# A transformer kernel's first attention stage: the order of VectorE's masked keys, copies written as maxima, and a bias added by TensorE

## The chip, the cores and the metric

The kernel runs on one NeuronCore of a Trainium2 chip. A core has five instruction streams that run beside each other and wait for each other by semaphores: TensorE (PE, matmuls and transposes into PSUM), VectorE (DVE), ScalarE (ACT), GpSimd (POOL) and SyncE (SP, which issues the DMAs here). The metric is the device time of one execution in microseconds, lower is better.

## The reference

The input x has 8 batches of 128 tokens with 128 features. Four layers follow each other, each added to x: a cross attention with 16 heads of width 8, a mixture of experts, a second cross attention and a small graph of six attention nodes. Only the first concerns the change:

```
q = layernorm(x) @ Wq.T + bq;  k = ctx @ Wk.T + bk;  v = ctx @ Wv.T + bv     # 16 heads of 8
scores = q k^T * 8**-0.5 + attn_mask;  scores[pad] = -inf
scores = scores + fside + fside                     # (8, 16, 128, 128), one array added twice
out = softmax(scores) v                             # heads joined to 128 features
x = x + out @ Wo.T + bo
```

## The kernel before

The first stage goes over the batches one by one. Every engine has a function `attn0(t)` and calls it for turns t = 0 to 10; in a turn the engine does a part of several batches. `t.before(k)` is batch t-k, or nothing where there is none. `cur` is batch t, for which keys and biases are prepared; `front` is batch t-1, whose scores and exponentials are computed; `back` is batch t-2, whose probabilities are turned by TensorE; `done` is batch t-3, whose values are weighted and projected. The order within a turn is written out by hand on each engine, and each engine works strictly in that order.

The heads are 8 wide, so the scores of one head are made by a matmul with all 128 features of q against keys in which the features of the other heads are set to zero. These are the masked keys `km`, 16 copies of a batch's keys times the columns of `head0`. VectorE makes the first eight heads (line 1155), GpSimd the other eight (line 373). A batch's scores come in four quarters of four heads.

- VectorE, per turn: the maxima of quarters 0 and 1 of `front` (line 1118, an addition of the biases with a maximum, four instructions a quarter); `ctxn` of `done` (1129); the reciprocal `rden` of the softmax's sums of `back` (1133); a copy of the first turned probabilities from PSUM (1108); the copy of `rden` into `rrow`, each of the 16 numbers repeated 8 times (1136); `x_all` of `done` as the projection plus `xbo` (1141); the copy of the values into `v_spread`, 8 columns for each head with zeros between (1148); quarter 2 of the maxima; the masked keys of `cur` (1155); another copy of turned probabilities; quarter 3 of the maxima.
- ScalarE, per turn: the exponentials of `front` by quarters, with their sums (line 900), each quarter behind VectorE's maxima of it; between them two copies of turned probabilities (895) and `r_bc` (920).
- TensorE, per turn: quarters 0 and 1 of the scores of `front` (543), the weighting of the values of `done` (568), two transposes of four heads of `back` (552), the projection of `done` (579), quarter 2, the other transposes, in later turns a small matmul on a bias of the last layer (529), the transpose of `rrow` (591), quarter 3. Scores need VectorE's `km` for quarters 0 and 1, and GpSimd's for quarters 2 and 3.
- GpSimd, per turn: `km` of `cur` (373), behind TensorE's quarter 3 of the batch two before; `xbo`, that is x plus the output's bias, of `back` (399); `am`, half the attention mask plus padding (381); and `am` added to the two halves of fside (387), each 128 x 1024.

SP loads fside of batch b into one of three buffers as ScalarE's exponentials of batch b-3 free it. Behind the stage stand, on all engines, the experts and second attention, and then the nodes.

Of the kernel before, what the change touches and what calls it, by code (L numbers as in the profile page):

```python
# [79 lines left out]
def xattn_ffn_kernel(nc, x_h, ctxT_h, fside_h, mask_h, wa_h, wb_h, wc_h, wd_h, cols_h, rows_h, out_h):  # L80
    ctx = ExitStack()
    with ctx:
# [87 lines left out]
        rrow = sb("rrow", [T, 2, E])  # L170
        r_bc = sb("r_bc", [E, 2, T])
        ctxn = sb("ctxn", [E, 2, T])
        xbo = sb("xbo", [T, 2, E])


        gate = pad_all[:, 4:8, :].rearrange("p b t -> p (b t)")
# [49 lines left out]
        for name in """zeroed ident_ready const_ready v_zeroed iota_ready passed half_am_ready pad_ready x_stats x_mv  # L226
            a_veps a_rstd a_xn a_xnT_ps a_xnT a_proj_ps a_bk a_k a_q a_v a_v_ps a_am a_bias a_vs
            a_km_dve a_km_pool a_s_ps a_nmax a_exp a_rden a_rrow a_pT_ps a_pT_act a_pT_dve a_r_ps
            a_r a_pv_ps a_ctxn a_o_ps a_x a_xbo kv_ps kv l_stats l_mv l_veps l_rstd l_nmr l_xn
            b_veps b_rstd b_nmr b_xn b_xnT_ps b_xnT b_gate_ps b_h_ps b_relu b_h2 b_gmax b_gsub  # L230
            b_gexp b_gsum b_top b_idx b_idxf b_gden b_rgden b_sel b_comb b_y_ps b_ym b_add b_x_ps
            b_x c_xnT_ps c_xnT c_q_ps c_q c_pr0 c_pr1 c_sc c_m c_sub c_exp c_l c_rl c_ev0 c_ev1 c_ev
            c_ctx_ps c_ctx c_ctxT_ps c_ctxT c_o_ps c_x n_xnT_ps n_xnT f_w_ps f_scl f_w f_wres f_wo
            f_b_ps f_bias f_bres f_bout half_ready k_ps kn d_proj_ps d_qk d_v d_km d_s_ps d_max d_exp d_rden
            d_pn d_pT_ps d_pT_act d_pT_dve d_pv_ps d_ctxn d_o_ps d_node e_T_ps e_fin
            e_veps e_rstd e_g e_xb e_out out_done""".split():
            s[name] = sem(name)
# [95 lines left out]
        def _(pool):  # L333
# [34 lines left out]
            def attn0(t):  # L368
                def mask_keys(b):

                    pool.wait_ge(s["a_k"], 2)
                    pool.wait_ge(s["a_s_ps"], 4 * b.n + 4)
                    pool.tensor_tensor(km[:, b.p, 8:16, :],
                                       kT_all[:, b.n, :].unsqueeze(1).to_broadcast([E, 8, T]),
                                       head0[:, 8:16].unsqueeze(2).to_broadcast([E, 8, T]),
                                       ALU.mult).then_inc(s["a_km_pool"], 1)

                def biases(b):

                    pool.wait_ge(s["a_bias"], 2 * b.n + 2)  # L380
                    pool.tensor_tensor(am[:, b.p, :], half_am[:, :], pad_all[:, b.n, :],
                                       ALU.add).then_inc(s["a_am"], 1)
                    pool.wait_ge(s["a_am"], b.n + 1)
                    for half in range(2):
                        pool.wait_ge(fs_landed[b.n % FS][half], 16 * (b.n // FS + 1))
                        heads = fs[:, b.n % FS, 8 * half:8 * half + 8, :]
                        pool.tensor_tensor(heads, heads, am[:, b.p, :].unsqueeze(1).to_broadcast([T, 8, T]),  # L387
                                           ALU.add).then_inc(s["a_bias"], 1)

                cur = t.before(0)  # L390
                starts = t.reg is None and t.off == 0
                if starts:
                    biases(cur)
                if cur is not None:
                    mask_keys(cur)
                if (b := t.before(2)) is not None:
                    pool.wait_ge(s["a_x"], b.n + 1)
                    pool.wait_ge(ld["rows"], 16)
                    pool.tensor_tensor(xbo[:, b.p, :], x_all[:, b.n, :], bo_row, ALU.add).then_inc(s["a_xbo"], 1)
                if cur is not None and not starts:  # L400
                    biases(cur)

# [91 lines left out]
        def _(pe):  # L494
# [38 lines left out]
            def attn0(t):  # L533
                front, back, done = t.before(1), t.before(2), t.before(3)

                def scores(b, k):

                    if k == 0:
                        pe.wait_ge(s["a_km_dve"], b.n + 1)
                    if k == 2:  # L540
                        pe.wait_ge(s["a_km_pool"], b.n + 1)
                    pe.wait_ge(s["a_nmax"], 4 * b.n + k + 1)
                    pe.matmul(ps[:, k, :], qT_all[:, b.n, :], km[:, b.p, 4 * k:4 * k + 4, :],  # L543
                              start=True, stop=True).then_inc(s["a_s_ps"], 1)

                def turn(b, k):

                    pe.wait_ge(s["a_exp"], 4 * b.n + k + 1)

                    pe.wait_ge(s["a_pT_dve" if k % 2 == 0 else "a_pT_act"], 2 * b.n + k // 2 + 2)  # L550
                    for h in range(4):
                        last = pe.transpose(ps[:, 4 + k % 2, 128 * h:128 * h + 128], prob[:, b.p, 4 * k + h, :],
                                            ident[:, :])
                    last.then_inc(s["a_pT_ps"], 1)

                if front is not None:
                    scores(front, 0)
                    scores(front, 1)
                if done is not None:
                    b = done  # L560

                    pe.wait_ge(s["a_vs"], b.n + 1)
                    pe.wait_ge(s["a_pT_dve"], 2 * b.n + 4)
                    pe.wait_ge(s["a_pT_act"], 2 * b.n + 4)
                    pe.wait_ge(s["a_x"], b.n + 2)
                    for u in range(4):
                        for j in range(4):
                            last = pe.matmul(ps[32 * j:32 * j + 32, 7, 0:128],
                                             v_spread[:, b.p, 128 * u + 32 * j:128 * u + 32 * j + 32],
                                             probT[:, 4 * j + u, :], start=(u == 0), stop=(u == 3))  # L570
                    last.then_inc(s["a_pv_ps"], 1)
                if back is not None:
                    turn(back, 0)
                    turn(back, 1)
                if t.n == NB + 1:
                    experts_start()
                if done is not None:
                    pe.wait_ge(s["a_ctxn"], done.n + 1)
                    pe.matmul(ps[:, 7, 128:256], ctxn[:, done.p, :], wa[:, 3, :],
                              start=True, stop=True).then_inc(s["a_o_ps"], 1)  # L580
                if front is not None:
                    scores(front, 2)
                if back is not None:
                    turn(back, 2)
                    turn(back, 3)

                    pe.wait_ge(s["a_rrow"], back.n + 1)
                    pe.wait_ge(s["a_r"], back.n + 1)
                    if back.n >= 2:
                        fold_bias(back.n - 2)  # L590
                    pe.transpose(ps[:, 6, 0:128], rrow[:, back.p, :], ident[:, :]).then_inc(s["a_r_ps"], 1)
                if front is not None:
                    scores(front, 3)
# [480 lines left out]
        def _(dve):  # L1074
# [27 lines left out]
            def attn0(t):  # L1102
# [28 lines left out]
                if back is not None:  # L1131
# [1 line left out]
                    dve.reciprocal(rden[:, back.p, :], den[:, back.p, :]).then_inc(s["a_rden"], 1)  # L1133
                    turned(back, 0)
                    dve.wait_ge(s["a_rden"], back.n + 2)
                    dve.tensor_copy(rrow[:, back.p, :].rearrange("p (h d) -> p h d", d=D0),
                                    rden[:, back.p, :].unsqueeze(2).to_broadcast([T, H0, D0])).then_inc(s["a_rrow"], 1)
                if done is not None:
                    dve.wait_ge(s["a_o_ps"], done.n + 1)
                    dve.wait_ge(s["a_xbo"], done.n + 1)  # L1140
                    dve.tensor_tensor(x_all[:, done.n, :], ps[:, 7, 128:256], xbo[:, done.p, :],
                                      ALU.add).then_inc(s["a_x"], 1)
                if front is not None:

                    b = front
                    if b.reg is not None or b.off >= 1:
                        dve.wait_ge(s["a_pv_ps"], b.n)
                    dve.tensor_copy(spread0(v_spread[:, b.p, :]),
                                    v_all[:, b.n, :].rearrange("p (j v d) -> p v j d", v=4, d=D0)).then_inc(s["a_vs"], 1)
                    neg_scores(front, 2)  # L1150
                if (b := t.before(0)) is not None:

                    dve.wait_ge(s["a_k"], 2)
# [2 lines left out]
                                      kT_all[:, b.n, :].unsqueeze(1).to_broadcast([E, 8, T]),  # L1156
                                      head0[:, 0:8].unsqueeze(2).to_broadcast([E, 8, T]),
                                      ALU.mult).then_inc(s["a_km_dve"], 1)
                if back is not None:
                    turned(back, 2)  # L1160
                if front is not None:
# [386 lines left out]
```

## Time and profile before

| | us |
|---|---|
| three runs, median | 424.22 (422.55 to 424.89) |
| the profiled execution | 426.15 |
| its span, from the first to the last instruction | 424.4 |
| VectorE busy in the span | 328.2 (77%) |
| TensorE busy in the span | 350.6 (83%) |
| GpSimd busy in the span | 273.2 (64%) |

Busy times are sums over the whole span, and the stages differ: the first attention runs to about 114 us. An instruction that waits inside itself for a resource counts as busy. The granted clock of TensorE is given as a share of 2.4 GHz.

### The profile page before, as it was taken

How to read it: one execution, taken by the hardware profiler on the slowest of the kernel's cores; microseconds unless marked ns; L12 is line 12 of the kernel's file. 1: busy time of each engine (PE TensorE's matmuls, PEld its weight loads, DVE VectorE, ACT ScalarE, POOL GpSimd, SP SyncE). 2: the span in 40 equal slices, each digit the busy share in tenths (PEclk: the TensorE clock that was granted, in tenths of full speed). 3: DMA queues.
4: the chain of work that ended last, by engine and by line, in shares of the span. 5: the costliest groups of instructions: out<-in, count | busy, mean ns of one | idle time of the engine just before them, and what ended most of it. 6: DMA issues, size and time to landing. Idle time of an engine off the chain costs nothing.

```text
span 424.4 us, 10411 instructions
## 1 busy us (share of the span) xinstructions
PE 350.6 (83%) x3304; PEld 269.6 (64%) x3304; DVE 328.2 (77%) x1072; ACT 290.6 (68%) x1241; POOL 273.2 (64%) x229
## 2 busy tenths in 40 slices
PE   3558696978998787999856889999999999999871
PEld 1324363646897677888734567777777777777650
DVE  4779988897483697787766478888888888888975
ACT  2158786776416543555522699999999999999950
POOL 7958969540003767788762267777777777676763
PEclk9699997969999999999966889999999999999996
DMA  7906555500000000000000000000000000000000
GB/s 280 426 9 198 151 155 147 149 0 2 2 2 0 0 2 2 0 2 3 0 0 2 1 3 2 2 2 2 2 2 2 2 2 2 2 2 5 7 21 26
DMA packets 10902, 17.15 MB, mean 40 GB/s; under 512 B 736, under 2 KB 8032, under 8 KB 10720
## 3 DMA queue, kind: packets, MB, share of 16 engines
q1 hardware_dynamic: 10848, 16.49, 11.9%
q8 instruction: 27, 0.44, 0.4%
q14 instruction: 27, 0.22, 0.2%
HBM read 15.96 MB, written 0.52 MB: 39 GB/s over the span
## 4 chain that ended last, share of the span: by engine, by line
PE 38%; POOL 4%; issue 3%; DVE 3%; ACT 2%; DVEq 0%; POOLq 0%
PE ps L781 11%; PE ps L799 7%; PE ps L854 6%; PE ps L834 3%; PE ps L837 2%; PE ps L823 2%; PE ps L825 2%; POOL big_c L464 2%; ACT big_c L1048 1%; PE ps L836 1%; PE ps L661 1%; POOL rstd_a L482 1%; POOL big_a L424 1%; DVE big_c L1393 0%; PE ps L712 0%
## 5 line engine op out<-in xcount | busy, mean ns | idle before, releaser
L1048 ACT ACTIVATE big_c<-ps,nmax 128x128 f32<-128x128 f32 x384 | 137.0, 385 | 4.1 <-DVE nmax L1429 3.8
L464 POOL TENSOR_TENSOR big_c<-big_c,rden 128x1024 f32<-128x1024 f32 x48 | 91.1, 1898 | 28.8 <-DVE rden L1442 28.8
L1048 ACT ACTIVATION_READ_ACCUMULATOR big_c<-ps,nmax 128x1 f32 x384 | 85.9, 224 | 0.0
L1429 DVE TENSOR_REDUCE nmax<-ps 128x2 f32<-128x256 f32 x144 | 66.3, 489 | 2.1 <-PE ps L799 1.9
L900 ACT ACTIVATE big_c<-big_a,nmax 128x128 f32<-128x128 f32 x128 | 49.6, 390 | 16.0 <-DVE nmax L1118 15.6
L781 PE MATMUL ps<-ident,big_c 128*128 128x128 f32 x384 | 52.0, 279 | 5.9 <-ACT big_c L1048 1.7
L781 PEld LDWEIGHTS ps<-ident,big_c 128*128 128x128 f32 x384 | 41.8, 142 | 17.7 <-issue 14.9
L543 PE MATMUL ps<-big_b,nodesT 128*128 128x512 f32 x64 | 35.9, 676 | 15.5 <-DVE big_b L1155 15.5
L799 PE MATMUL ps<-big_b,big_a 32*128 32x256 f32 x384 | 34.5, 426 | 5.0 <-issue 2.3
L387 POOL TENSOR_TENSOR big_a<-big_a,am 128x1024 f32<-128x1024 f32 x16 | 37.4, 2364 | 0.6
L1118 DVE CUSTOM_DVE_ANT_0 big_a<-ps,big_a 128x128 f32<-128x128 f32 x128 | 29.0, 284 | 7.0 <-PE ps L543 7.0
L1457 DVE TENSOR_SCALAR nodesT<-ps,bias_out 128x128 f32<-128x128 f32 x48 | 16.8, 350 | 22.7 <-PE ps L837 21.0
L645 PE MATMUL ps<-nodesT,wb 128*128 128x128 f32 x256 | 32.6, 276 | 1.3 <-ACT big_c L943 1.3
L1449 DVE COPY big_d<-ps 128x512 f32<-128x512 f32 x48 | 32.6, 678 | 0.2 <-PE ps L781 0.2
L680 PE MATMUL ps<-wb,big_b 128*128 128x128 f32 x256 | 32.3, 275 | 0.0
L1060 ACT ACTIVATE big_d<-ps 128x512 f32<-128x512 f32 x48 | 29.2, 609 | 4.2 <-PE ps L781 4.2
L645 PEld LDWEIGHTS ps<-nodesT,wb 128*128 128x128 f32 x256 | 30.7, 193 | 1.5 <-ACT big_c L943 1.5
L854 PE MATMUL ps<-big_d,v 128*32 128x128 f32 x768 | 30.9, 279 | 0.5 <-DVE big_d L1449 0.4
L943 ACT ACTIVATE big_c<-ps 128x512 f32<-128x512 f32 x32 | 18.9, 589 | 17.2 <-PE ps L645 17.2
L680 PEld LDWEIGHTS ps<-wb,big_b 128*128 128x128 f32 x256 | 30.4, 192 | 0.0
L543 PEld LDWEIGHTS ps<-big_b,nodesT 128*128 128x128 f32 x64 | 11.6, 210 | 27.8 <-DVE big_b L1155 21.9
L854 PEld LDWEIGHTS ps<-big_d,v 128*32 128x32 f32 x768 | 18.1, 109 | 15.9 <-issue 14.9
(186 smaller groups left out, 831.5 us busy)
## 6 DMA issues: line engine op xcount, KB each, us to landing
big_a<-in_fside SPq DMA_DIRECT2D x16, 512.0 KB, 4.7
wd<-in_wd SPq DMA_DIRECT2D x6, 512.0 KB, 5.7
wb<-in_wb SPq DMA_DIRECT2D x1, 2052.0 KB, 14.9
x_all<-in_x SPq DMA_DIRECT2D x1, 512.0 KB, 3.5
ctxT<-in_ctxT SPq DMA_DIRECT2D x1, 512.0 KB, 4.4
rows<-in_rows SPq DMA_DIRECT2D x1, 512.0 KB, 5.9
out<-wb SPq DMA_DIRECT2D x8, 64.0 KB, 1.6
wa<-in_wa SPq DMA_DIRECT2D x1, 320.0 KB, 5.4
```

Of the source, the lines that this page charges most:

```text
L387: pool.tensor_tensor(heads, heads, am[:, b.p, :].unsqueeze(1).to_broadcast([T, 8, T]), ALU.add).then_inc(s["a_bias"], 1)
L464: pool.tensor_tensor(p3[:, i % 3, :, :], p3[:, i % 3, :, :], rden3[:, i % 2, :].unsqueeze(2).to_broadcast([T, H3, T]), ALU.mult).then_inc( ...
L543: pe.matmul(ps[:, k, :], qT_all[:, b.n, :], km[:, b.p, 4 * k:4 * k + 4, :], start=True, stop=True).then_inc(s["a_s_ps"], 1)
L645: last = pe.matmul(ps[:, k % 2, 128 * m:128 * m + 128], w1[:, 4 * k + m, :], xnT_b[:, b, :], start=True, stop=True)
L680: last = pe.matmul(ps[:, 4 + e // 4, 128 * (e % 4):128 * (e % 4) + 128], h2[:, b % 2, j, :], w2[:, j, :], start=(j % 2 == 0), stop=(j % 2 ...
L781: last = pe.transpose(ps[:, 2 * first_pair(i) + k, 128 * h:128 * h + 128], p3[:, i % 3, 4 * k + h, :], ident[:, :])
L799: pe.matmul(ps[:, bank, 0:256], qk[32 * j:32 * j + 32, b, 0, :], km3[32 * j:32 * j + 32, i % 3, :, :], start=True, stop=True).then_inc(s[" ...
L854: last = pe.matmul(ps[32 * j:32 * j + 32, 7, 0:128], v3[:, b, 128 * u + 32 * j:128 * u + 32 * j + 32], p3T[:, 2 * j + u, :], start=(u == 0 ...
L900: last = act.activation(prob[:, b.p, h, :], fs[:, b.n % FS, h, :], ACT.Exp, scale=-1.0, bias=nmax[:, b.p, h:h + 1], accum_out=den[:, b.p, ...
L1048: act.activation(p3[:, i % 3, 4 * k + h, :], ps[:, bank, col:col + 128], ACT.Exp, bias=nmax3[:, i % 2, 4 * k + h:4 * k + h + 1], accum_out ...
L1429: dve.tensor_reduce(nmax3[:, i % 2, 2 * first:2 * first + 2 * tiles].rearrange("p (j h) -> p j h", h=2), ps[:, bank:bank + tiles, 0:256].r ...
L1449: dve.tensor_copy(p3T[:, 0:4, :].rearrange("p h t -> p (h t)"), ps[:, 2 * first_pair(i), :]).then_inc(s["d_pT_dve"], 1)
```

## The change

Four edits, all in `attn0`. VectorE's copies into `rrow` and `v_spread` become maxima over an added axis of one element, which give the same numbers. VectorE's masked keys stand ahead of the copy into `v_spread` and of quarter 2 of the maxima, no longer behind them. GpSimd makes no `xbo`; instead TensorE adds a second matmul, the identity times a row of the bias, onto the projection in PSUM, and VectorE adds that to `x_all` in place.

```
 GpSimd
-                if (b := t.before(2)) is not None:
-                    pool.wait_ge(s["a_x"], b.n + 1)
-                    pool.wait_ge(ld["rows"], 16)
-                    pool.tensor_tensor(xbo[:, b.p, :], x_all[:, b.n, :], bo_row, ALU.add).then_inc(s["a_xbo"], 1)
 TensorE
                     pe.wait_ge(s["a_ctxn"], done.n + 1)
-                    pe.matmul(ps[:, 7, 128:256], ctxn[:, done.p, :], wa[:, 3, :],
-                              start=True, stop=True).then_inc(s["a_o_ps"], 1)
+                    pe.wait_ge(ld["rows"], 16)
+                    pe.matmul(ps[:, 7, 128:256], ctxn[:, done.p, :], wa[:, 3, :], start=True, stop=False)
+                    pe.matmul(ps[:, 7, 128:256], ident[:, :], bo_row, start=False,
+                              stop=True).then_inc(s["a_o_ps"], 1)
 VectorE
-                    dve.tensor_copy(rrow[:, back.p, :].rearrange("p (h d) -> p h d", d=D0),
-                                    rden[:, back.p, :].unsqueeze(2).to_broadcast([T, H0, D0])).then_inc(s["a_rrow"], 1)
+                    wide = rden[:, back.p, :].unsqueeze(2).to_broadcast([T, H0, D0])
+                    dve.tensor_reduce(rrow[:, back.p, :].rearrange("p (h d) -> p h d", d=D0), wide.unsqueeze(3),
+                                      AX_X, ALU.max).then_inc(s["a_rrow"], 1)
                 if done is not None:
                     dve.wait_ge(s["a_o_ps"], done.n + 1)
-                    dve.wait_ge(s["a_xbo"], done.n + 1)
-                    dve.tensor_tensor(x_all[:, done.n, :], ps[:, 7, 128:256], xbo[:, done.p, :],
+                    dve.tensor_tensor(x_all[:, done.n, :], ps[:, 7, 128:256], x_all[:, done.n, :],
                                       ALU.add).then_inc(s["a_x"], 1)
-                if front is not None:
-                    b = front
-                    if b.reg is not None or b.off >= 1:
-                        dve.wait_ge(s["a_pv_ps"], b.n)
-                    dve.tensor_copy(spread0(v_spread[:, b.p, :]),
-                                    v_all[:, b.n, :].rearrange("p (j v d) -> p v j d", v=4, d=D0)).then_inc(s["a_vs"], 1)
-                    neg_scores(front, 2)
                 if (b := t.before(0)) is not None:
...
                                       head0[:, 0:8].unsqueeze(2).to_broadcast([E, 8, T]),
                                       ALU.mult).then_inc(s["a_km_dve"], 1)
+                if front is not None:
+                    b = front
+                    if b.reg is not None or b.off >= 1:
+                        dve.wait_ge(s["a_pv_ps"], b.n)
+                    values = v_all[:, b.n, :].rearrange("p (j v d) -> p v j d", v=4, d=D0)
+                    dve.tensor_reduce(spread0(v_spread[:, b.p, :]), values.unsqueeze(4), AX_X,
+                                      ALU.max).then_inc(s["a_vs"], 1)
+                    neg_scores(front, 2)
                 if back is not None:
                     turned(back, 2)
```

## Rows read from the trace of the kernel before

**Rows 1.** Busy us and instructions by engine in turn 5, granted clock, DMA.
```profile
60.60:72.30 11.70, 8.49 (x66) 5.28 (x65) 10.76 (x42) 8.30 (x40) 11.54 (x9) 0.84 0.52 150
```

**Rows 2.** Waits of the first stage: waiter, releaser, total us, times, longest.
```profile
PE ps L543 <- DVE big_b L1155: 15.5, 6, 3.3
ACT big_c L900 <- DVE nmax L1118: 15.6, 14, 4.1
POOL big_b L373 <- PE ps L543: 15.2, 4, 5.0
```

**Rows 3.** Three VectorE lines: ns shortest/median/longest, first and last start, form.
```profile
L1148 DVE COPY v_spread<-nodesT x8: 211/219/2199, 28.5 to 97.4; 128x128 f32<-128x128 f32 x8
L1136 DVE COPY rrow<-rden x8: 216/530/1782, 36.1 to 106.3; 128x128 f32<-128x128 f32 x8
L1155 DVE TENSOR_TENSOR big_b<-nodesT,head x8: 1212/1624/2709, 23.3 to 88.7; 128x1024 f32<-128x1024 f32 x8
```

**Rows 4.** VectorE's timeline in turn 5: start, duration, line, operation.
```profile
63.53 1.32 DVE L1136 COPY rrow<-rden 128x128 f32<-128x128 f32 x1
64.78 0.28 DVE L1141 TENSOR_TENSOR x_all<-ps,xbo 128x128 f32<-128x128 f32 x1
64.98 2.20 DVE L1148 COPY v_spread<-nodesT 128x128 f32<-128x128 f32 x1
67.10 0.28 DVE L1118 CUSTOM_DVE_ANT_0 big_a<-ps,big_a 128x128 f32<-128x128 f32 x1
...
67.94 2.09 DVE L1155 TENSOR_TENSOR big_b<-nodesT,head 128x1024 f32<-128x1024 f32 x1
```

**Rows 5.** GpSimd's timeline in turns 5 and 6.
```profile
62.39 4.70 POOL L387 TENSOR_TENSOR big_a<-big_a,am 128x1024 f32<-128x1024 f32 x2
67.03 1.92 POOL L373 TENSOR_TENSOR big_b<-nodesT,head 128x1024 f32<-128x1024 f32 x1
68.89 1.45 POOL L399 TENSOR_TENSOR xbo<-x_all,rows 128x128 f32<-128x128 f32 x1
70.30 0.45 POOL L381 TENSOR_TENSOR am<-half_am,pad_all 128x128 f32<-128x128 f32 x1
70.83 4.67 POOL L387 TENSOR_TENSOR big_a<-big_a,am 128x1024 f32<-128x1024 f32 x2
```

**Rows 6.** ScalarE's timeline around the ends of turns 2, 4, 5, 8.
```profile
42.60 0.39 ACT L900 ACTIVATE big_c<-big_a,nmax 128x128 f32<-128x128 f32 x1
...
61.90 0.39 ACT L900 ACTIVATE big_c<-big_a,nmax 128x128 f32<-128x128 f32 x1
...
68.05 0.40 ACT L900 ACTIVATE big_c<-big_a,nmax 128x128 f32<-128x128 f32 x1 [2.12 <-DVE nmax L1118]
...
69.61 0.57 ACT L895 ACTIVATE big_d<-ps 128x512 f32<-128x512 f32 x1
70.08 0.26 ACT L920 ACTIVATE r_bc<-ps 128x128 f32<-128x128 f32 x1
...
102.69 0.39 ACT L900 ACTIVATE big_c<-big_a,nmax 128x128 f32<-128x128 f32 x1
...
104.07 0.60 ACT L933 ACTIVATE nodesT<-ps 128x512 f32<-128x512 f32 x1 [0.90 <-PE ps L629]
```

**Rows 7.** TensorE's timeline in turns 3, 5 and 6 (each matmul is two passes).
```profile
45.93 1.02 PE L543 MATMUL ps<-big_b,nodesT 128*128 128x512 f32 x2
...
63.16 0.39 PE L579 MATMUL ps<-wa,ctxn 128*128 128x128 f32 x2
...
65.85 1.02 PE L543 MATMUL ps<-big_b,nodesT 128*128 128x512 f32 x2
70.08 3.78 PE L543 MATMUL ps<-big_b,nodesT 128*128 128x512 f32 x4 [3.21 <-DVE big_b L1155]
```

**Rows 8.** Second stage's timeline: a VectorE sum beside a GpSimd product.
```profile
174.15 2.22 POOL L424 TENSOR_TENSOR big_a<-q,kv_all 128x512 f32<-128x512 f32 x1 [0.22 <-DVE q L1330]
175.07 0.68 DVE L1302 TENSOR_REDUCE l<-big_a 128x64 f32<-128x512 f32 x1
```

More of the change, by code:

```diff
@@ L172, in xattn_ffn_kernel @@
         ctxn = sb("ctxn", [E, 2, T])
-        xbo = sb("xbo", [T, 2, E])
         gate = pad_all[:, 4:8, :].rearrange("p b t -> p (b t)")
@@ L228, in xattn_ffn_kernel @@
             a_km_dve a_km_pool a_s_ps a_nmax a_exp a_rden a_rrow a_pT_ps a_pT_act a_pT_dve a_r_ps
-            a_r a_pv_ps a_ctxn a_o_ps a_x a_xbo kv_ps kv l_stats l_mv l_veps l_rstd l_nmr l_xn
+            a_r a_pv_ps a_ctxn a_o_ps a_x kv_ps kv l_stats l_mv l_veps l_rstd l_nmr l_xn
             b_veps b_rstd b_nmr b_xn b_xnT_ps b_xnT b_gate_ps b_h_ps b_relu b_h2 b_gmax b_gsub
```

## The prediction

> **What bounds the kernel now.** I read the page's slices first, to find the stage, then the busy times by stretch, the waits of the first stage, and last the timelines of its engines, turn by turn, because the chain of waits, followed back from the end, stops short of this stage. In the stretch of turn 5 no engine is full by work alone: 11.7 us, of which TensorE is busy 8.5, VectorE 10.8, ScalarE 8.3 and GpSimd 11.5 [rows 1]. VectorE's 10.8 is mostly waiting inside instructions. The waits say the same from outside: TensorE waited 15.5 us for VectorE's masked keys and ScalarE 15.6 us for VectorE's maxima, while GpSimd waited 15.2 us for TensorE's scores [rows 2].
>
> The durations say what VectorE waits for. The copy into v_spread takes from 0.21 to 2.20 us, the one into rrow 0.22 to 1.78, the masked keys 1.21 to 2.71, each always of one shape [rows 3]. Lay the timeline of turn 5 beside GpSimd's. GpSimd's two bias adds run from 62.39 to 67.09, 2.35 each [rows 5]. The copy into rrow starts at 63.53 and ends at 64.85, just after the first add. The one into v_spread starts at 64.98 and ends at 67.18, just after the second. The masked keys start at 67.94 and end at 70.03, 1.08 after GpSimd's masked keys (67.03 + 1.92 = 68.95) [rows 4, 5]. So these three can't run beside a GpSimd instruction; the one that is second waits to the end of the first. It goes the other way too: xbo, 0.46 alone, takes 1.45 at 68.89 because VectorE's keys hold it off. VectorE, waiting, gets its turn between two GpSimd instructions.
>
> My mark of a turn is the start of its last exponential on ScalarE: 42.60 in turn 2, 61.90 in turn 4, 102.69 in turn 8 [rows 6]. That is 60.1 us for six turns, 10.0 each.
>
> **The change part by part.** *The two copies become maxima.* The trace has no maximum over one element. The nearest row is a sum of 512 elements of SBUF to 64 results: 0.68 us, and it lies wholly inside a GpSimd instruction of two inputs (174.15 to 176.37) without being longer [rows 8]. So such an instruction does not wait for GpSimd. The Trainium skill, "SBUF — State Buffer", section "Who interferes with whom", has it as a rule that on trn2 tensor_reduce never contends with GpSimd, whereas copies in a two-port mode do; this trace agrees, 0.68 inside a GpSimd instruction. If the maxima took the port like copies, the rrow maximum would inherit the keys' wait, the keys would follow it, and some 0.35 us per turn would be lost, over five turns 1.8, which from the sum below makes 417. For the price: 0.68/512 per element gives 0.17 plus a start, about as the 128x128 addition (0.28, and 0.20 from start to start [rows 4]); 0.68/64 per result gives 1.37. The lower bound is a free copy, 0.21 long [rows 3]. I take the addition's 0.28, 0.20 from start to start: the element rate is the same, and the results of the nearest row came without a visible cost each. Saved in turn 5: 1.1 us at rrow, 2.0 at v_spread.
>
> *The masked keys ahead of the spread.* Their request moves from behind a quarter of maxima (0.84, 67.10 to 67.94) and the spread to right behind the addition to x_all. In turn 5 that would be: mark 61.90, rrow at 63.53 (mark + 1.63), x_all 0.15 later, keys at mark + 2.0. There the bias adds are running, always: the keys still wait. The saving is not that the wait goes, but that three waits become one.
>
> *GpSimd.* It loses xbo: 0.46 of its turn, or 1.45. What is left: masked keys 1.86, am 0.53, the adds 4.67, together 7.06 [rows 5]. Nothing else sits behind xbo but am and the adds, which come earlier; xbo's wait for x_all at the end of the stage goes as well.
>
> *TensorE* gets a second matmul on the output's sum. The pair of passes of the first takes 0.39 [rows 7], so 0 to 0.39 for each of eight; in turns 2 to 8 it lies in TensorE's free time ahead of the third quarter of scores. In turns 9 and 10 VectorE waits for exactly this result, and I charge 0.2 each, 0.4. If the cover went in every turn it would be at most 8 x 0.39 = 3.1. VectorE's addition now reads x_all instead of xbo, in the same form: nothing. TensorE's new wait for the load of rows costs nothing, since VectorE passes the same wait ahead of the stage. No DMA is moved; by the code SP's loads follow ScalarE's exponentials and come earlier with them.
>
> **The new turn.** Follow the loop from one mark:
> 1. TensorE ends the last scores of the next turn 4.97 after the mark (61.90 to 66.87) and GpSimd's keys start at 67.03: mark + 5.13. In turn 3, with no bias fold on TensorE, it is 46.95 + 0.15, that is mark + 4.5 [rows 5, 6, 7].
> 2. GpSimd's turn without xbo: 7.06. VectorE's keys request some two microseconds after the next mark, which falls in the second add, and start at its end.
> 3. Keys 1.08; spread 0.20; 0.95 from the quarter of maxima to the third quarter of exponentials (67.10 to 68.05); 2.03 to the r_bc copy (70.08), 0.25 for it and three exponentials of 0.39, 1.17: together 5.68 to the mark two turns on [rows 4, 6].
>
> Two turns: 5.13 + 7.06 + 5.68 = 17.87, 8.93 each, where before they took 20.0. The keys' own wait is about 1.4 in each. ScalarE would need four quarters of 4 x 0.39, two copies of 0.47 (69.61 to 70.08) and 0.25 [rows 6]: 7.4, so it is not the bound, nor is VectorE.
>
> From 42.60 (turns 1 and 2 I leave as they are: the keys of turn 1 gain, those of turn 2 meet the adds): turn 4 at 42.6 + 4.5 + 7.06 + 5.68 = 59.8; turn 6 at 77.7; turn 7 at 86.6. Turn 8 has no keys and no GpSimd in the way: between ScalarE's 7.4 and 8.93, I take 7.6, mark 94.2. Its exponentials end at 94.7, and ScalarE's next work, which began at 104.07 [rows 6], can begin at 94.8: 9.3 earlier, and everything behind moves with it, as the stages behind wait for nothing but this stage's results. Less 0.4 for TensorE: 8.9. The profiled execution took 426.15 (span 424.4), so 417.2 in its terms; it was 0.5% above the median of the three runs, 424.22, from which 8.9 gives **415.3**.
>
> **The rivals.** *The gap between the adds.* If the request comes before the first add has ended (a turn under 7.9 does it), the keys slip in there, and GpSimd's own sum becomes the turn: 7.06 + 1.08 = 8.14. Five turns save 4.0 more: 411.3. For it: rrow did get through there at 64.8. Against it: the request at mark + 2.0 is a microsecond late for it by my loop.
>
> *Dear maxima.* At 1.37 each the one of the spread adds 1.17 to step 3, 0.6 per turn over five turns, and turn 8, without a wait to hide the other, 2.3: 420.5.
>
> *The slower side: TensorE's clock.* TensorE was granted 0.84 of its speed in turn 5 [rows 1]: behind an idle of 3.21 us it fell, and two quarters of scores took 3.78, 0.95 a pass, against 0.51 at 65.85 [rows 7]: the lower level, 1.2 GHz, against 2.4. At full clock I estimate a turn's TensorE work as 8.5 less half of the 2.2 us of slow scores in that stretch, 7.4. My loop leaves it idle some 1 us at a time, so the clock should stay up. If it fell anyway for more than four tenths of this work (7.4 x (1 + 0.85 x 0.41) = 10.0), TensorE would set the turn and the kernel would be slower; at half, 10.5, it gives 427.5. "TensorE: Matmul & The Clock Gate" in the Trainium skill, Part 1, says that the throttled state is the default and activity releases it; the trace agrees in that the fall came behind idleness, 3.21 us.
>
> *Given back.* The later stages could hold an anchor that doesn't move: 424. Against it: the loads are released by this stage's exponentials, and nothing else in the code holds the later stages to a time.
>
> **How the numbers follow.** The loop as told 0.62 (its own range 412.5 to 418, from 1 us either way on turns 1 and 8 and from the copies' bounds), the gap 0.12, dear maxima 0.10, the clock 0.09, given back 0.07. Faster by over 0.5% (2.1 us, about what a measurement here can tell): 0.84; within it 0.07; slower 0.09. The range reaches over the first three: 410.5 to 421.
>
> **What would show it.** Right: rrow and v_spread writes at one duration near 0.3 us in every turn; the masked keys longer than 1.21 in nearly every turn and ending 1.1 after a bias add; marks some 8.9 apart; the granted clock near 1 up to turn 8; the second stage as long as before and starting 9 us earlier. Wrong: maxima over 1 us, or long exactly when GpSimd runs; keys that start between the two adds (the faster rival); idle times of TensorE over 2 us with slow scores behind them; a stretch after 115 us that is longer.

## The result, and the profile after

The changed kernel takes 420.14 us in the median of 22 runs (415.36 to 422.62), the kernel before 425.18 (419.75 to 429.22): ratio 0.9883, 95% interval 0.9852 to 0.9913, 5.0 us less. The forecast was 8.9 less; the measured time lies in its range and on its side, with a little over half of the gain. Ratios here and below leave out executions more than 1.5% above the fastest of the same kernel (two of e1's six, three of e5's six), so that a ratio need not be the quotient of the medians beside it. The profiled execution has a span of 418.7 us against 424.4 and a granted clock of 0.954 against 0.939.

The marks (starts of the last exponential of a turn, read from ScalarE's timelines) say where the 5.7 us between the two spans come from:

| kernel | mark 1 | 2 | 3 | 4 | 5 | 6 | 7 | 8 | 2 to 8 |
|---|---|---|---|---|---|---|---|---|---|
| before | 34.30 | 42.60 | 52.88 | 61.90 | 72.67 | 82.81 | 92.58 | 102.69 | 60.1 |
| after | 35.48 | 44.13 | 53.41 | 61.44 | 71.07 | 79.09 | 88.73 | 96.53 | 52.4 |

The six turns became 7.7 us shorter; the head came out 1.5 longer; and behind mark 8 another 0.4 was lost (the second of GpSimd's powers in the experts' norm starts 5.7 earlier than before, 120.29 against 126.01, where the mark is 6.2 earlier). Together 5.7.

Three VectorE lines of the changed kernel, in ns shortest/median/longest, to be laid beside [rows 3]:

```profile
L1156 DVE TENSOR_REDUCE v_spread<-nodesT x8: 272/274/280, 31.6 to 91.1; 128x128 f32<-128x128 f32 x8
L1136 DVE TENSOR_REDUCE rrow<-rden x8: 269/275/278, 36.7 to 100.1; 128x128 f32<-128x128 f32 x8
L1146 DVE TENSOR_TENSOR big_b<-nodesT,head x8: 1224/2299/3389, 26.1 to 80.9; 128x1024 f32<-128x1024 f32 x8
```

Both maxima have one duration whatever GpSimd does. The masked keys have become longer: their median went from 1.62 to 2.30 us, the longest from 2.71 to 3.39. VectorE's and GpSimd's timelines of the changed kernel in turns 4 and 5 show on what they wait; to be read against [rows 4, 5]:

```profile
55.25 1.77 DVE L1146 TENSOR_TENSOR big_b<-nodesT,head 128x1024 f32<-128x1024 f32 x1
56.95 0.27 DVE L1156 TENSOR_REDUCE v_spread<-nodesT 128x128 f32<-128x128 f32 x1
...
63.27 3.38 DVE L1146 TENSOR_TENSOR big_b<-nodesT,head 128x1024 f32<-128x1024 f32 x1
66.58 0.27 DVE L1156 TENSOR_REDUCE v_spread<-nodesT 128x128 f32<-128x128 f32 x1
```
```profile
51.24 4.69 POOL L386 TENSOR_TENSOR big_a<-big_a,am 128x1024 f32<-128x1024 f32 x2
58.48 1.90 POOL L372 TENSOR_TENSOR big_b<-nodesT,head 128x1024 f32<-128x1024 f32 x1 [2.54 <-PE ps L538]
60.33 0.46 POOL L380 TENSOR_TENSOR am<-half_am,pad_all 128x128 f32<-128x128 f32 x1
60.87 4.70 POOL L386 TENSOR_TENSOR big_a<-big_a,am 128x1024 f32<-128x1024 f32 x2
```

The adds of turn 4 end at 51.24 + 4.69 = 55.93 and the keys, asked for at 55.25, end 1.09 later, at 57.02. In turn 5 the first add ends at 60.87 + 2.35 = 63.22. The keys come at 63.27, 0.05 too late, and wait for the second add (65.57): 3.38 in place of 1.21. The waits between engines, as in [rows 2]:

```profile
POOL big_b L372 <- PE ps L538: 15.9, 6, 7.0
ACT big_c L898 <- DVE nmax L1116: 12.1, 7, 3.2
PE ps L538 <- DVE big_b L1146: 3.6, 5, 1.6
```

TensorE hardly waits for the keys now (3.6 us, before 15.5), because they come early in VectorE's turn; ScalarE still waits 12.1 us for maxima. GpSimd still waits 15.9 for scores: it is not full. TensorE's clock stays up as well: granted 1.00 in every turn from mark 2 to mark 8, where before it was 0.81 to 0.93. The stretch of [rows 1], here granted 1.00 instead of 0.84:

```profile
60.60:72.30 11.70, 9.93 (x110) 6.90 (x106) 10.76 (x49) 9.45 (x48) 10.61 (x7) 1.00 0.45 141
```

### The profile page after: what moved, and what is told of

Read it like the earlier page. It is cut to its first block, busy times and chain, and to the rows that moved or that the text cites. A ratio compares the mean times of both kernels' runs of the same rounds, so it can differ in the third digit from the quotient of the medians.

```text
span 418.7 us, 10427 instructions
## 1 busy us (share of the span) xinstructions
PE 348.8 (83%) x3320; PEld 270.7 (65%) x3320; DVE 325.4 (78%) x1072; ACT 289.5 (69%) x1241; POOL 266.9 (64%) x221
## 4 chain that ended last, share of the span: by engine, by line
PE 38%; POOL 4%; issue 3%; DVE 3%; ACT 2%; DVEq 0%; POOLq 0%
PE ps L779 11%; PE ps L797 7%; PE ps L852 6%; PE ps L832 3%; PE ps L835 2%; PE ps L821 2%; PE ps L823 2%; POOL big_c L459 2%; ACT big_c L1046 1%; PE ps L834 1%; PE ps L659 1%; POOL rstd_a L477 1%; POOL big_a L419 1%; DVE big_c L1393 0%; PE ps L710 0%
## 5 line engine op out<-in xcount | busy, mean ns | idle before, releaser
L898 ACT ACTIVATE big_c<-big_a,nmax 128x128 f32<-128x128 f32 x128 | 49.5, 391 | 12.3 <-DVE nmax L1116 12.1
L538 PE MATMUL ps<-big_b,nodesT 128*128 128x512 f32 x64 | 32.8, 629 | 3.6 <-DVE big_b L1146 3.6
L941 ACT ACTIVATE big_c<-ps 128x512 f32<-128x512 f32 x32 | 18.8, 589 | 17.4 <-PE ps L643 17.4
L852 PEld LDWEIGHTS ps<-big_d,v 128*32 128x32 f32 x768 | 18.1, 109 | 15.9 <-issue 14.9
L372 POOL TENSOR_TENSOR big_b<-nodesT,head 128x1024 f32<-128x1024 f32 x8 | 15.8, 1979 | 15.9 <-PE ps L538 15.9
```

The lines of the kernel that those rows point to most:

```text
L852: last = pe.matmul(ps[32 * j:32 * j + 32, 7, 0:128], v3[:, b, 128 * u + 32 * j:128 * u + 32 * j + 32], p3T[:, 2 * j + u, :], start=(u == 0 ...
L898: last = act.activation(prob[:, b.p, h, :], fs[:, b.n % FS, h, :], ACT.Exp, scale=-1.0, bias=nmax[:, b.p, h:h + 1], accum_out=den[:, b.p, ...
```

## The experiments

The theory of the waits says: a VectorE instruction that copies from SBUF to SBUF, or reads two tensors there, waits for the end of the GpSimd instruction that runs; in this stage that wait sits in a loop over two turns. Its rivals gave the gain to the new order, to GpSimd's shorter turn, or to TensorE's clock.

**One part alone, and all but the order.** Four kernels. e1: the kernel before with the two `tensor_reduce` in place of the copies. e2: the kernel before with only the block of the masked keys moved. e3: the kernel before without `xbo`, with the second matmul. e4: the changed kernel with

```
-                if (b := t.before(0)) is not None:
-                    ... the masked keys ...
                 if front is not None:
                     ... spread of the values ...
                     neg_scores(front, 2)
+                if (b := t.before(0)) is not None:
+                    ... the masked keys ...
```

> The kernel before, with only the two copies as maxima; xbo stays on GpSimd and the masked keys stay behind the third quarter of maxima. Theory of the waits (each VectorE instruction that reads two SBUF tensors or copies SBUF to SBUF waits for the end of the GpSimd instruction that runs, and this wait sits in a loop over two turns): the keys' request comes a microsecond later than in the changed kernel, and what follows them to the mark two turns on is shorter (keys 1.08, turned copy 0.6, fourth maxima 0.95, three exponentials 1.17: 3.8 in place of 5.68), so two turns take 5.13 + 7.52 + 3.8 = 16.45, 8.2 a turn against 8.8 in the changed kernel: marks of turns 2 to 8 some 49 us apart, ratio to before near 0.975. Theory that the reorder is what gained: no more than half of the changed kernel's gain, marks 56 us apart or more.

> The kernel before, with only VectorE's masked keys moved ahead of the spread of the values; both copies stay copies and xbo stays. Theory of the waits: the rrow copy now waits for the second bias add in the keys' place, the keys follow at once, and the copy into v_spread ends near the start of GpSimd's keys and hits them in some turns: 12.65 + 0.35 + 5.68 = 18.7 for two turns, up to 20.6 where v_spread waits; 9.3 to 10.3 a turn, marks of turns 2 to 8 some 54 to 60 us apart, ratio 0.985 to 1.0. Theory that the reorder is what gained: marks 53 us apart as in the changed kernel.

> The kernel before, with only xbo taken from GpSimd and the bias added by TensorE. Theory of the waits: GpSimd's adds end 0.46 earlier in each turn (1.45 where the keys held xbo off), the copies and keys wait as before: marks of turns 2 to 8 some 57 to 59 us apart instead of 60.1, ratio 0.99 to 1.0. Theory that GpSimd's shorter turn is what gained: 53 us as in the changed kernel.

> The changed kernel with the masked keys back behind the spread and the third quarter of maxima; maxima and TensorE's bias stay. Theory of the waits: two turns take 5.13 + 7.06 + 3.8 = 16.0, 8.0 a turn, marks of turns 2 to 8 some 48 us apart, 4 us less than in the changed kernel (52.4): the reorder costs what it was meant to save. Theory that the reorder gains: marks over 53 us apart.

| | median us | before, run beside them | ratio (95%) | marks 2 to 8 |
|---|---|---|---|---|
| e1, maxima only | 417.76 | 424.24 | 0.9796 (0.9733 to 0.9860) | 50.7 |
| e2, order only | 427.26 | 424.24 | 1.0082 (1.0048 to 1.0115) | 60.6 |
| e3, bias only | 426.34 | 424.24 | 1.0049 (1.0016 to 1.0082) | 57.4 |
| e4, all but the order | 417.92 | 424.24 | 0.9854 (0.9812 to 0.9896) | 48.9 |

The maxima alone give all of the gain: the medians of e1 and of the kernel beside it lie 6.5 us apart (0.985), against 5.0 for the whole change. That they give more than the whole change is not shown, as the intervals of the two ratios still touch. The order alone makes the kernel slower, with a loop of 60.6 where the theory of the waits gave 54 to 60 and a ratio of at most 1.0. The bias alone is slightly slower too, although its loop in the profile is 2.7 us shorter. TensorE's second matmul explains 0.4 of that: from mark 8 to GpSimd's second power in the experts' norm it is 23.75 to 23.77 us in e3, e4, e6, e7 and the changed kernel, and 23.31 to 23.33 in six with `xbo` (before, e1, e2, e5, e9, e10). The rest is not shown; the profile of before, at 426.15, lies above the median of its own runs in either set (425.18 and 424.24), so its loop of 60.1 may be longer than usual. The theory that the order gained is out, and so is GpSimd's shorter turn.

The loops of e4 and e1 follow the theory of the waits. Two turns of e4 take 16.1 to 16.2 from mark 3 on, where the theory gave 16.0, and its loop is 3.5 us shorter than that of the changed kernel, where the theory gave 4. In time that advantage is not shown: the ratios are 0.9854 and 0.9883, each inside the other's interval. VectorE's and GpSimd's timelines of e1 show the same wait in the old place:

```profile
62.74 0.28 DVE L1137 TENSOR_REDUCE rrow<-rden 128x128 f32<-128x128 f32 x1
...
64.68 2.23 DVE L1157 TENSOR_TENSOR big_b<-nodesT,head 128x1024 f32<-128x1024 f32 x1
```
```profile
61.12 4.71 POOL L387 TENSOR_TENSOR big_a<-big_a,am 128x1024 f32<-128x1024 f32 x2
66.23 2.44 POOL L373 TENSOR_TENSOR big_b<-nodesT,head 128x1024 f32<-128x1024 f32 x1 [0.40 <-PE ps L543]
```

The keys still wait for the second add (65.83) and end 1.08 behind it, 1.0 us of wait, but the third quarter of maxima is already done by then, so ScalarE goes on. Moved ahead of these maxima, the same wait also holds ScalarE's third quarter of exponentials. The turns of e1 from mark 3 to 7 take 8.45 us, where the loop by the expectation gave 8.2: VectorE's keys, once they run, hold off GpSimd's keys (2.44 in place of 1.90), half a microsecond in two turns that the expectation left out.

**TensorE's clock.** This rival is not out; it is a part of the gain. From mark 2 to mark 8 TensorE was granted 0.86 before, 0.94 in e2 and e3, whose copies still wait, and 1.00 in e1, e4 and the changed kernel. In that stretch it stood idle twice for 3.05 to 3.34 us in each of before, e2 and e3, and never for more than 1.61 in the other three. One execution of e3 has both levels. Its four turns between marks 2 and 6 (stretch and length, busy us and instructions of TensorE, its weight loads, VectorE, ScalarE and GpSimd, the granted clock, DMA):

```profile
44.38:54.73 10.35, 7.17 (x44) 4.20 (x37) 9.34 (x33) 7.51 (x38) 10.07 (x5) 0.83 0.51 152
54.73:65.16 10.43, 10.43 (x94) 6.37 (x96) 8.07 (x49) 7.72 (x37) 4.73 (x4) 0.84 0.52 153
65.16:76.12 10.96, 7.78 (x75) 4.99 (x70) 10.86 (x41) 7.49 (x36) 10.23 (x5) 1.00 0.52 145
76.12:83.79 7.67, 7.67 (x75) 5.00 (x71) 7.49 (x41) 7.38 (x37) 4.78 (x4) 1.00 0.76 203
```

In both pairs one copy into v_spread waits (2.19 us long). At 0.83 and 0.84 the two turns take 20.8, and TensorE has work in all of the second; at 1.00 they take 18.6. Two turns take 16.2 in e4, which differs from e3 by the maxima alone. So of 4.6 us in two turns some 2.5 come at full clock, from the waits, and some 2.1 with the clock, by one execution of each. An idle of 3.18 us stands in both pairs (before 52.13 and before 73.53), so why the clock fell in one and not in the other is not shown.

**The head, and the order again.** The head's eight normalised batches are VectorE tensor_scalar instructions from SBUF to SBUF, and they meet GpSimd's first adds. In the timelines they start at 8.53 and take 8.84 us in all before, 10.43 after:

```profile
8.53 8.84 DVE L1087 TENSOR_SCALAR nodesT<-x_all,mv_a,rstd_a 128x128 f32<-128x128 f32 x8 [1.78 <-POOL rstd_a L359]
```
```profile
8.66 10.43 DVE L1085 TENSOR_SCALAR nodesT<-x_all,mv_a,rstd_a 128x128 f32<-128x128 f32 x8 [1.78 <-POOL rstd_a L358]
```

A wait of GpSimd for these writes, called the gate, lets them end first; it is put into the kernel before (e5), the changed one (e6) and the one of e4 (e7):

```
 GpSimd, ahead of attn0
             pool.wait_ge(s["const_ready"], 2)
+            pool.wait_ge(s["a_xn"], NB)
```

> The kernel before, with one wait more: GpSimd starts its first bias adds only when VectorE has written all eight normalised batches (tensor_scalar from SBUF to SBUF, in three of eight cases held behind a GpSimd instruction, so that they took 8.84 us). Theory that these writes lose a race against GpSimd, by one to two us more or less from run to run: they now end near 11 us, mark 2 comes 4 to 6 us earlier than 42.6, the time falls by as much, and the runs lie closer together than the 7 us of before. Rival, that the head of the kernel is covered by GpSimd's adds anyway: mark 2 within 1 us of 42.6, no gain.

> The changed kernel with the same wait. Theory that the missing part of the forecast gain is the head, which came out 1.5 us later in the changed kernel's profile only by the race: marks of turns 2 to 8 within 1 us of 52.4, and this kernel lies 7 to 8 us below the gated kernel before, where the ungated ones lie 5 apart. Rival, that the kernel before usually has a shorter loop than the 60.1 us of its profile: 5 us apart here too, with the gated kernel before showing marks of about 57.

> The changed kernel with the same wait and the masked keys back in their old place. Theory of the waits (a turn of 8.1 instead of 8.8): marks of turns 2 to 8 within 1 us of 48.9, and 3 to 4 us less time than the gated changed kernel. Theory that the order is worth nothing either way: within 1 us of it.

| | runs, us | median | ratio to before (95%) | mark 2 | marks 2 to 8 |
|---|---|---|---|---|---|
| e5, before + gate | 410.4, 410.8, 411.0, 419.9, 422.1, 423.4 | 415.43 | 0.9701 (0.9615 to 0.9788) | 36.98 | 50.5 |
| e6, changed + gate | 408.5 to 410.7 | 409.94 | 0.9686 (0.9635 to 0.9736) | 35.23 | 49.2 |
| e7, old order + gate | 408.6 to 410.2 | 409.66 | 0.9679 (0.9631 to 0.9726) | 36.40 | 48.7 |

The head theory holds for the head: the writes take 3.0 us instead of 8.84 (first line below), mark 2 comes 5.6 us earlier than in the first profile of before. Much of the rest of the expectations failed in an instructive way. The runs of e5 do not lie closer together: they fell near 410 and at 420 to 423, and its profile, of the first kind, shows a turn of 8.43 us with the copies still in it. The three runs at 420 to 423 were granted a lower clock (0.935 to 0.950, the others 0.959 to 0.963); none of them was profiled, so what made them long is not shown. The gated changed kernel turns in 8.03 us, not in 8.8, and lies 5.5 us below the median of e5, not 7 to 8; below the runs of e5 near 410 it lies by less than 1. So where the requests fall well, the copies cost next to nothing, and the change is worth little. The order is worth nothing there either (0.3 us between e6 and e7). The timelines of e5, the head and a turn of the stage:

```profile
8.77 3.00 DVE L1088 TENSOR_SCALAR nodesT<-x_all,mv_a,rstd_a 128x128 f32<-128x128 f32 x8 [1.78 <-POOL rstd_a L359]
...
47.05 0.28 DVE L1137 COPY rrow<-rden 128x128 f32<-128x128 f32 x1
...
47.45 0.29 DVE L1149 COPY v_spread<-nodesT 128x128 f32<-128x128 f32 x1
48.99 2.21 DVE L1156 TENSOR_TENSOR big_b<-nodesT,head 128x1024 f32<-128x1024 f32 x1
```
```profile
44.94 1.89 POOL L374 TENSOR_TENSOR big_b<-nodesT,head 128x1024 f32<-128x1024 f32 x1
46.79 0.45 POOL L400 TENSOR_TENSOR xbo<-x_all,rows 128x128 f32<-128x128 f32 x1
47.21 0.45 POOL L382 TENSOR_TENSOR am<-half_am,pad_all 128x128 f32<-128x128 f32 x1
47.74 5.68 POOL L388 TENSOR_TENSOR big_a<-big_a,am 128x1024 f32<-128x1024 f32 x2
```

Here both copies fall among GpSimd's two short instructions and wait less than 0.1, and the keys take their turn between the two adds (5.68 for the pair instead of 4.7). GpSimd runs without a pause: 1.85 + 0.42 + 0.53 + 5.64 = 8.44, which is the turn. In e6 it is the same with the keys between GpSimd's keys and am; the two timelines:

```profile
53.12 1.77 DVE L1147 TENSOR_TENSOR big_b<-nodesT,head 128x1024 f32<-128x1024 f32 x1
```
```profile
51.91 1.91 POOL L373 TENSOR_TENSOR big_b<-nodesT,head 128x1024 f32<-128x1024 f32 x1
53.77 1.45 POOL L381 TENSOR_TENSOR am<-half_am,pad_all 128x128 f32<-128x128 f32 x1
55.29 4.72 POOL L387 TENSOR_TENSOR big_a<-big_a,am 128x1024 f32<-128x1024 f32 x2
```

**The wait removed at its source (e8).** With the gate, the eight columns of head0 go once into an unused corner of a PSUM bank:

```
+        head_ps = ps[:, 7, 256:264]
 VectorE, ahead of attn0
+            dve.tensor_copy(head_ps, head0[:, 0:8]).then_inc(s["head_ps"], 1)
+            dve.wait_ge(s["head_ps"], 1)
 the masked keys
-                                      head0[:, 0:8].unsqueeze(2).to_broadcast([E, 8, T]),
+                                      head_ps.unsqueeze(2).to_broadcast([E, 8, T]),
```

> The changed kernel with the same wait, and the eight columns of head0 that VectorE multiplies the keys with copied once to PSUM, so that its masked keys read only one tensor in SBUF. Theory of the waits: the keys take near 1.2 us in every turn and never wait; the turn is then 2.0 + 5.68 = 7.7, close to ScalarE's own 7.4, marks of turns 2 to 8 some 46 us apart, and 6 to 7 us less time than the gated changed kernel. Rival, that GpSimd's 7.06 us of work and the waits for TensorE keep the turn: 50 us or more.

Measured: 404.37 us (402.83 to 406.41), ratio 0.9555 (0.9499 to 0.9610), marks 2 to 8 45.8 us apart, 5.6 us less time than e6 (6 to 7 were expected). The keys, and GpSimd beside them:

```profile
L1150 DVE TENSOR_TENSOR big_b<-nodesT,ps x8: 1208/1210/1222, 16.0 to 64.6; 128x1024 f32<-128x1024 f32 x8
```
```profile
56.37 4.69 POOL L388 TENSOR_TENSOR big_a<-big_a,am 128x1024 f32<-128x1024 f32 x2
61.02 1.89 POOL L374 TENSOR_TENSOR big_b<-nodesT,head 128x1024 f32<-128x1024 f32 x1
```

All eight take 1.21 us, the one at 57.05 in the middle of a bias add that is no longer for it. With one input in PSUM neither waits for the other, and the turn is 7.5 us, next to the 7.4 that ScalarE is busy in it.

**The runs of e5, the bias, and two second profiles.** e9 is e5 with the copies as maxima; e10 is e8 with the bias back on GpSimd (`xbo`), TensorE's second matmul out; e11 and e12 are the kernel before and the changed kernel, unaltered, for another profile each.

> The kernel before with the gate on GpSimd's first adds and with the two copies as maxima; order and xbo as before. Six runs of the gated kernel before fell in two groups, near 410.5 and 420 to 423, and its profile, of the fast group, has a regular turn of 8.43 us in which no copy waits. Theory that the loop has two rhythms, and that the copies' waits are what holds the slow one of 10 us a turn: without them all runs lie in one group at 410 to 412, marks of turns 2 to 8 some 50.5 us apart. Rival, that the two groups come from elsewhere (the head, TensorE's clock): two groups here too, 10 us apart.

> The kernel with the heads' columns in PSUM and the gate, but with the output's bias back on GpSimd (xbo). Theory that GpSimd's work of 7.06 us has room in a turn of 7.5: xbo's 0.42 just fits, marks of turns 2 to 8 some 46 us apart, and the 0.4 us of the added matmul at the end come back: 403.5 to 404.5, equal to the kernel with TensorE's bias within 0.3%. Rival, that GpSimd becomes the bound with xbo: a turn of 7.6 to 8, 1 to 3 us slower than with TensorE's bias.

> The kernel before once more, for a second profile. Theory that the head is a race: the eight normalised batches end near 17.4 us with five of them ahead of GpSimd's first add, as in the first profile, or near 19.2 with four, as in the changed kernel's; the marks of turns 2 to 8 lie 57 to 61 us apart. If the change itself moved the head: 17.4 again, and mark 2 at 42.6.

> The changed kernel once more, for a second profile. By the race either head can come, and the rhythm follows it: marks of turns 2 to 8 at 52.4 with turns of 9.6 and 8.0 in alternation, or, where the keys' request comes just ahead of the end of the first bias add, 8.0 in each, near 49, and a time near 416 like the lowest of its runs. If the change itself moved the head: 19.1 again and 52.4.

e9: 411.76 (410.29 to 415.43), ratio 0.9712 (0.9655 to 0.9769), marks 50.6 apart. No run lies at 420 as three of e5's six do, which speaks for the copies as the cause of those; six runs of each do not show it, and the rival by TensorE's clock stays open. One group, as expected, it is not: the six spread over 5 us, and their times go with the granted clock, from 0.966 at 410.29 to 0.946 at 415.43. Which of the two is the cause is open.

e10: 402.94 (402.35 to 404.77), ratio 0.9498 (0.9455 to 0.9541), marks 45.2 apart: the lowest median of the study, 21 us under before, though its interval overlaps that of e8. xbo just fits into GpSimd's turn: from 25.71 us to the end of its last add at 70.49 GpSimd never stands idle for more than 0.1. TensorE's bias gains nothing, and costs its 0.4 behind mark 8. The profile of e8 is 2.7 us longer than that of e10, though its mark 8 is 0.75 earlier. So e8 loses 3.4 behind mark 8, and half of it is TensorE's clock right there, in eight matmuls of the next stage (e8, then e10):

```profile
77.46 3.41 PE L603 MATMUL ps<-wc,ctxT 128*128 128x256 f32 x8 [1.27 <-DVE nmax L1120]
```
```profile
78.21 1.97 PE L605 MATMUL ps<-wc,ctxT 128*128 128x256 f32 x8 [1.27 <-DVE nmax L1122]
```

The same idle of 1.27 stands ahead of both; e8 was granted 0.56 from 77.40 to 80.80, e10 1.00 in its like. From mark 8 to GpSimd's second power e8 needs 25.45 us, e10 23.31; with the 0.4 of TensorE's bias out, that is 1.7. The other 1.3 come behind that power.

e11: 427.29 us, marks 43.76 to 103.28, 59.5 apart, the head as long as in the changed kernel:

```profile
8.44 10.36 DVE L1087 TENSOR_SCALAR nodesT<-x_all,mv_a,rstd_a 128x128 f32<-128x128 f32 x8 [1.78 <-POOL rstd_a L359]
```

e12: 420.24 us, head 10.74 long, marks 43.37, 51.70, 60.40, 69.37, 78.07, 87.05, 94.86: 51.5 apart, with turns of 8.7 and 9.0, neither of the two rhythms expected. The head differs from one execution of a kernel to the next: in the kernel before it ended at 17.4 and, in e11, at 18.8. Both profiles of the changed kernel have it late (19.1 and 19.6), so that the change has no part in it is not shown. Between these two profiles the spans differ by 7.2 us, 425.6 against 418.4.

## Why the prediction was right, point by point

- *The copies wait for GpSimd and the maxima don't.* Right: 0.27 to 0.28 in every turn. The price taken, 0.28 long, is the one measured, and dear maxima are out. One reading on the way was too strong: VectorE's 10.8 us in turn 5 are not "mostly" waiting. Against the shortest durations of [rows 3] the two copies and the keys waited 1.1, 2.0 and 0.9 there, 4.0 together.
- *The loop over two turns, 17.87.* Right, term by term: from mark 3 (53.41) to GpSimd's keys 5.07, to the end of its adds (65.57) 7.09, to mark 5 (71.07) 5.50, together 17.66, forecast 5.13, 7.06 and 5.68. From marks 4 and 5 on it is 17.65 and 17.66, and in e12, with its more even turns, 17.67, 17.67 and 17.68. That the sum stands while the two turns share it as 9.6 and 8.0 or as 9.0 and 8.7 is what the loop claims: a turn's keys wait for adds whose start was set two marks earlier. The keys waited 0.56 and 2.17 in alternation, 1.4 in the mean, as forecast. Marks 2 to 8: 52.4, forecast 51.6. The 0.8 comes from the end, where the longer turn of the pair fell on turn 7 (9.64 in place of 8.93), and turn 8 took 7.8, forecast 7.6.
- *TensorE's clock.* The forecast had it as a slower side that would not come, and it did not: 1.00 from mark 2 to 8. But the loop's first term, 5.13, is a row at full clock. In the next turn before, with the scores of [rows 7] late and at the lower clock, the same way from the mark to GpSimd's keys took 7.70:

```profile
72.67 0.39 ACT L900 ACTIVATE big_c<-big_a,nmax 128x128 f32<-128x128 f32 x1
```
```profile
80.37 1.90 POOL L373 TENSOR_TENSOR big_b<-nodesT,head 128x1024 f32<-128x1024 f32 x1 [4.87 <-PE ps L543]
```

  So the sum counts on TensorE at full clock in every turn and does not say so. By e3 that is worth some 2 us in two turns.
- *ScalarE's next work 0.8 nearer to its last exponential.* This term was mis-sized: it is 0.8 us that did not come. That work waits for TensorE's transposes behind VectorE's last maxima, and starts 1.38 after the mark, as before (102.69 and 104.07 in [rows 6]). ScalarE's timeline after:

```profile
96.53 0.39 ACT L898 ACTIVATE big_c<-big_a,nmax 128x128 f32<-128x128 f32 x1
...
97.91 0.60 ACT L931 ACTIVATE nodesT<-ps 128x512 f32<-128x512 f32 x1 [0.90 <-PE ps L627]
```

- *TensorE's second matmul 0.4.* Measured 0.4 behind mark 8, and the same in every kernel that has it but e8 and e12, which a lower clock made longer there (25.45 and 25.19).
- *Turns 1 and 2 as they are.* This is the larger mis-sized term: mark 2 came 1.53 later. It need not be the change: e11 has the kernel before with mark 2 at 43.76. The profile on which the sum stood reached mark 2 1.2 us earlier than the next profile of the same program.
- Together: 8.9 - 0.8 (loop) - 0.8 (ScalarE) - 1.5 (head) = 5.8, the 5.7 between the spans. Between the medians it is 5.0. A part of the runs of both kernels lies outside these rhythms (419.75 before, 415.4 to 416.3 after), and which rhythm those had was not profiled.
- *The range.* Here there was luck. The loop's own range ended at 418, and 420.14 lies outside it. The stated range reached to 421 because dear maxima were priced at 420.5, and that mechanism is out. One of the missing microseconds is the base: the forecast counts from 424.22, the median of three runs, and over 22 runs the kernel before has 425.18.
- *The gap between the adds.* As a rival it was priced at a turn of 8.14 and ruled out by a microsecond. The request missed that gap by 0.05 us in turn 5. With the gate the rival's price was about right: e6 turns in 8.03 with GpSimd never idle, though its keys slip in behind GpSimd's keys; between the adds they run in e5. It deserved more than 0.12.
- *What each part is worth.* The prediction costed the keys' new place as a gain, three waits in one. The runs say otherwise: the maxima alone give the whole gain, the order alone costs 0.8%, and with the maxima in place the old order has the shorter loop (48.9 against 52.4). That step was wrong, though the sum for the change as a whole was not: it counted the waits that the new place saves beside the old copies, and never worked out the maxima with the keys in the old place. Behind the keys' new place stands the quarter of maxima for which ScalarE waits.

## What to carry to other kernels

Where VectorE and GpSimd work beside each other, look for one VectorE form with several durations: it is waiting inside itself. In this kernel another form cured the wait, a maximum over one element in place of a copy, an operand in PSUM for a product; moving the instruction did not (e2). Put an instruction that must wait behind the ones that others wait for. Look at TensorE's clock in each turn, too: a wait elsewhere that leaves TensorE idle may be paid a second time in the turn that follows. And where two engines trade turns at instruction ends, take more than one profile before adding up terms: two profiles of one program came out with turns of 9.6 and 8.0 or of 9.0 and 8.7, and the runs of another lay up to 13 us apart, more than the change is worth.

## What the runs showed of the hardware that was not expected

- One operand in PSUM freed both sides: 128 x 1024 products took 1.21 us in all eight cases beside GpSimd's 2.35 us adds, where with both operands in SBUF they took up to 3.39.
- A request that came some 0.05 us behind an instruction's start waited for the whole of it: the keys of turn 5 took 3.38 us in place of 1.21.
- The tensor_scalar instructions of the head, with two scalars per partition, wait for GpSimd as the copies do: eight took 10.4 us among GpSimd's instructions and 3.0 ahead of its adds.
- Two turns took 20.8 us with TensorE granted 0.83 and 0.84, and the next two of the same execution 18.6 at 1.00, with one copy of 2.19 us in each pair (e3).
- A kernel with fixed instructions had runs 10 us apart (e5: 410.4 to 411.0 and 419.9 to 423.4). The longer ones had the lower granted clock; the cause is open.
